# TensorE's program as a two-pass loop of four conditional parts, with six fewer warming products

**Profile.** The page is one execution under the profiler, slowest core; times in us unless marked ns, Lnnn a source line. Parts: engine busy times, 40 slices in busy tenths (PEclk is TensorE's granted clock), DMA queues, the critical chain, the costliest instruction groups (busy, mean ns, idle before and its releaser), DMA issues.

```text
span 125.3 us, 2443 instructions; the slowest of 8 cores (120.6 to 125.3 us)
## 1 busy us (share of the span) xinstructions
PE 108.4 (87%) x921; PEld 84.3 (67%) x921; DVE 81.0 (65%) x194; ACT 72.0 (57%) x116; POOL 71.4 (57%) x61
## 2 busy tenths in 40 slices
PE   0099889999999989999993999919997999999990
PEld 0099764878988866766662677718844788988870
DVE  2698425899559645997761575734489799990022
ACT  2970767593588799896992589996056000302000
POOL 8994125499998894466999997449908000000000
PEclk9999999999999999999999599996899999999999
DMA  3999999999991000003999999999982000000011
GB/s 58 194 320 316 306 343 304 246 309 235 324 219 38 0 0 3 0 0 77 234 321 245 320 317 325 313 314 269 265 285 90 0 5 0 0 0 0 0 42 42
DMA packets 13255, 20.92 MB, mean 167 GB/s; under 512 B 1542, under 2 KB 4870, under 8 KB 13244
## 3 DMA queue, kind: packets, MB, share of 16 engines
q1 hardware_dynamic: 13088, 20.62, 56.5%
q10 hardware_dynamic: 156, 0.14, 0.4%
HBM read 20.50 MB, written 0.26 MB: 166 GB/s over the span
## 4 chain that ended last, share of the span: by engine, by line
PE 55%; DVE 17%; ACT 11%; issue 8%; DMA 4%; POOL 2%; ACTq 0%; DVEq 0%
PE ps L1511 10%; PE ps L1333 5%; PE ps L1273 5%; PE ps L348 4%; PE ps L1366 4%; PE ps L1303 4%; PE ps L350 4%; PE ps L349 4%; DMA bias_raw<-in_qkv_b 4%; DVE wq_lo L848 3%; POOL rot L468 2%; PE ps L1094 2%; ACT wm L571 2%; DVE stats L791 2%; PE ps L1117 2%
## 5 line engine op out<-in xcount | busy, mean ns | idle before, releaser
L462 POOL TENSOR_TENSOR wq_lo<-wq_raw,wq_hi 128x512 fp32r<-128x512 f32 x10 | 15.1, 1524 | 9.5 <-ACT wq_hi L576 9.5
L348 PE MATMUL ps<-wq_hi,h_lo 128*128 128x512 f32 x36 | 15.6, 434 | 0.0
L350 PE MATMUL ps<-wq_hi,h_hi 128*128 128x512 f32 x36 | 14.2, 394 | 0.0
L349 PE MATMUL ps<-wq_lo,h_hi 128*128 128x512 f32 x36 | 14.1, 391 | 0.0
L528 POOL TENSOR_TENSOR w_lo<-w,w_hi_later 128x512 fp32r<-128x512 f32 (+1 forms) x9 | 10.4, 1180 | 5.6 <-ACT w_hi_later L685 5.6
L671 ACT ACTIVATE probs<-ps 128x512 f32<-128x512 f32 (+1 forms) x16 | 11.0, 704 | 4.4 <-PE ps L1309 4.3
L1194 PE MATMUL ps<-silu_pad 128*128 128x128 f32 x46 | 7.9, 344 | 6.1 <-DVE silu_pad L767 6.1
L1333 PE MATMUL ps<-probs,v_sb 128*32 128x96 f32 (+3 forms) x256 | 8.2, 246 | 5.2 <-issue 5.2
L1511 PE MATMUL ps<-w,hid_t 128*128 128x256 f32 x56 | 12.4, 379 | 0.0
L1194 PEld LDWEIGHTS ps<-silu_pad 128*128 128x128 f32 x46 | 7.4, 253 | 6.5 <-DVE silu_pad L767 6.1
L913 DVE CUSTOM_DVE_ANT_0 masked<-ps,mask_late 128x512 bf16<-128x512 f32 x16 | 10.7, 689 | 1.6 <-PE ps L1273 1.5
(11 more groups left out here) (164 smaller groups left out, 272.9 us busy)
## 6 DMA issues: line engine op xcount, KB each, us to landing
wm<-in_wmod SPq DMA_DIRECT2D x4, 1024.0 KB, 13.9
w<-in_w1t SPq DMA_DIRECT2D x3, 1024.0 KB, 14.2
w<-in_w2t SPq DMA_DIRECT2D x3, 1024.0 KB, 16.6
wm<-in_wmod SPq DMA_DIRECT2D x4, 512.0 KB, 9.7
wq_raw<-in_qkv_w SPq DMA_DIRECT2D x2, 1024.0 KB, 12.3
xk<-in_x_keys SPq DMA_DIRECT2D x4, 256.0 KB, 5.3
wq_raw<-in_qkv_w SPq DMA_DIRECT2D x4, 256.0 KB, 9.8
ow<-in_out_w SPq DMA_DIRECT2D x1, 1024.0 KB, 11.5
```

Source lines behind the costliest of these rows:

```text
L348: eng.matmul(out_ap, l_lo, r_hi, start=k == 0, stop=False, skip_group_check=True)
L349: eng.matmul(out_ap, l_hi, r_lo, start=False, stop=False, skip_group_check=True)
L350: mm = eng.matmul(out_ap, l_hi, r_hi, start=False, stop=k == len(lhs) - 1, skip_group_check=True)
L462: pool.tensor_tensor(wq_lo[:, n, k, :], wq_raw[:, n, k, :], wq_hi[:, n, k, :].bitcast(F32), ALU.subtract).then_inc(s_wql_pool, 1)
```

**Old kernel.**

| | before |
|---|---|
| time, median of 3 runs (lowest to highest) | 126.12 us (125.69 to 128.04) |
| the profiled execution's own time | 127.06 us |
| its span on the slowest core (all cores) | 125.3 us (120.6 to 125.3) |
| PE busy | 108.4 us (87%), 921 matmuls |
| DVE, ACT, POOL busy | 81.0, 72.0, 71.4 us |
| chain that ended last | PE 55%, DVE 17%, ACT 11%, issue 8%, DMA 4%, POOL 2% |

**Computes.**

```python
mod = (_silu(c) @ wmod).reshape(2, 6, 1, 512)
sa, ca, ga, sb, cb, gb = mod[:, 0], ..., mod[:, 5]
ga = (2 * (ga >= 0) - 1) * maximum(abs(ga), 0.25)          # gb alike
h = layernorm(x) * (1 + ca) + sa                           # x: 2 x 512 x 512
x = x + ga * attention(h)     # 32 heads of 16, rotary, causal, qkv 512x1536 and out 512x512
h = layernorm(x) * (1 + cb) + sb
# ffn: 1792 units; in each block of 32 only the unit with the largest (h @ c1.T @ c2.T) is kept
x = x + gb * ffn(h)           # relu(w1[idx] . h), then the same rows of w2t, weighed and summed
```

**Modification.** All of TensorE's program is put into one loop of two passes. The body is four parts, each under its own condition `visit > 0`. In the pass with `visit` 0 no part runs, and the sequencer only goes from one condition to the next; in the pass with `visit` 1 all four run, in the order of before. The calls of the attention loop are gathered in a Python helper `quad(g)`, which is unrolled as before. The warming products ahead of the first modulation rows are 12 instead of 18. No other engine's program is touched.

```diff
-WARM = 18
+WARM = 12
...
-            pe.wait_ge(s_silu, 1)
-            keep_warm(WARM, BANK_WARM)
-            mod_rows(0)
...
+            def quad(g):
+                scores_by_key(g, 0)
+                scores_ahead(g, 0)
+                transpose_with_max(g + 1)
...
+            with pe.Fori(0, 2) as visit:
+                with pe.If(visit > 0):
+                    pe.wait_ge(s_silu, 1)
+                    keep_warm(WARM, BANK_WARM)
+                    mod_rows(0)
...
+                    scores_by_query(13)
+                    scores_by_key(0, 1)
+                    for g in range(1, 4):
+                        quad(g)
+                with pe.If(visit > 0):
+                    for g in range(4, QUADS - 1):
+                        quad(g)
+                with pe.If(visit > 0):
+                    transpose_contexts(0)
+                    scores_by_key(QUADS - 1, 0)
...
+                    project(1)
+                    mod_sums(STEPS[SB], range(1, 2))
+                    transpose_context_rows(3)
+                with pe.If(visit > 0):
+                    project(2)
+                    project(3)
...
+                    for half in range(2):
+                        ffn_sums(2, half)
+                        ffn_sums(3, half)
```

More of the change, by code:

```diff
@@ L1194, in keep_warm @@
                     pe.matmul(ps[:, bank, 0:KB * STRIP], silu_cols, silu_cols, start=True, stop=True)
-            pe.wait_ge(s_silu, 1)
-            keep_warm(WARM, BANK_WARM)
-            mod_rows(0)
-            pe.wait_ge(s_sel, 16)
-            keep_warm(3, BANK_WARM)
             def transpose_normalized(j):
@@ L1209, in transpose_normalized @@
                 mm.then_inc(s_lnt, 1)
[L1211 to L1217, removed]
-            V = [unit_of["v", j] for j in range(TB)]
[L1220 to L1249, removed]
+            V = [unit_of["v", j] for j in range(TB)]
             def scores_by_query(w):
@@ L1368, in project @@
                         mm.then_inc(s_o, 1)
[L1372 to L1400, removed]
             def scores_ahead(g, i):
@@ L1408, in _ @@
             LATE = PART_QUADS[0].stop + 1
[L1409 to L1466, removed]
             def units(n, ks=range(KB)):
@@ L1514, in ffn_sums @@
                     mm.then_inc(s_y, 1)
[L1516 to L1536, removed]
+            def quad(g):
+                scores_by_key(g, 0)
+                scores_ahead(g, 0)
+                transpose_with_max(g + 1)
+                if g != LATE:
+                    contexts(g - 1, range(0, 1))
+                scores_ahead(g, 1)
+                scores_by_key(g, 1)
+                scores_ahead(g, 2)
+                if g == LATE:
+                    scores_ahead(g, 3)
+                    contexts(g - 1, range(0, 1))
+                contexts(g - 1, range(1, TB))
+                if g != LATE:
+                    scores_ahead(g, 3)
@@ new lines, in _ @@
+            with pe.Fori(0, 2) as visit:
[3 more added lines that the diff above has]
+                    mod_rows(0)
+                    pe.wait_ge(s_sel, 16)
+                    keep_warm(3, BANK_WARM)
+                    transpose_normalized(0)
+                    mod_sums(0)
+                    for j in range(1, TB):
+                        transpose_normalized(j)
+                    mod_rows(1)
+                    mod_sums(1)
+                    keep_warm(2, BANK_WARM)
+                    qkv(0, range(0, 1))
+                    pe.wait_ge(s_modout, 1)
+                    mod_rows(2)
+                    qkv(1, range(0, 1))
+                    pe.wait_ge(s_modout, 2)
+                    mod_rows(3)
+                    mod_sums(2)
+                    qkv(2, range(0, 1))
+                    mod_sums(3)
+                    for u in range(3):
+                        qkv(u, range(1, 2))
+                    for k in range(2, KB):
+                        qkv(0, range(k, k + 1))
+                        qkv(1, range(k, k + 1))
+                    qkv(2, range(2, KB))
+                    qkv(3)
+                    qkv(4)
+                    transpose_keys(0)
+                    qkv(V[0], range(0, 2))
+                    transpose_keys(1)
+                    qkv(V[1], range(0, 2))
+                    qkv(V[0], range(2, KB))
+                    transpose_keys(2)
+                    qkv(V[1], range(2, KB))
+                    qkv(V[2], range(0, 1))
+                    transpose_keys(3, range(1))
+                    transpose_queries(0)
+                    qkv(V[2], range(1, 2))
+                    qkv(V[2], range(2, 3))
+                    scores_by_query(0)
+                    scores_by_query(1)
+                    qkv(V[2], range(3, KB))
+                    scores_by_query(2)
+                    scores_by_query(3)
+                    transpose_keys(3, range(1, 2))
+                    scores_by_query(4)
+                    transpose_queries(1)
+                    scores_by_query(5)
+                    scores_by_query(6)
+                    transpose_with_max(0)
+                    scores_by_query(7)
+                    qkv(V[3], range(0, 1))
+                    scores_by_query(8)
+                    qkv(V[3], range(1, 2))
+                    scores_by_key(0, 0)
+                    scores_by_query(9)
+                    qkv(V[3], range(2, 3))
+                    scores_by_query(10)
+                    qkv(V[3], range(3, KB))
+                    transpose_with_max(1)
+                    scores_by_query(11)
+                    scores_by_query(12)
+                    pe.wait_ge(s_kc[1], TB)
+                    mod_sums(STEPS[GA])
+                    scores_by_query(13)
[8 more added lines that the diff above has]
+                    scores_by_key(QUADS - 1, 0)
+                    scores_by_key(QUADS - 1, 1)
+                    contexts(QUADS - 2, range(0, 1))
+                    contexts(QUADS - 2, range(1, TB))
+                    transpose_context_rows(0)
+                    transpose_context_rows(1)
+                    transpose_contexts(1)
+                    contexts(QUADS - 1, range(0, 1))
+                    contexts(QUADS - 1, range(1, TB))
+                    mod_sums(STEPS[SB], range(0, 1))
+                    project(0)
+                    transpose_contexts(2)
+                    transpose_context_rows(2)
+                    project(1)
[4 more added lines that the diff above has]
+                    project(3)
+                    mod_rows(STEPS[CB])
+                    mod_rows(STEPS[GB])
+                    mod_sums(STEPS[SB], range(2, KB))
+                    mod_sums(STEPS[CB])
+                    for half in range(2):
+                        pe.wait_ge(s_xn, len(NORM_DVE) + 1 + half)
+                        if half == 1:
+                            pe.wait_ge(s_modout, DONE[SB])
+                        for k in range(half * KB // 2, (half + 1) * KB // 2):
+                            mm = pe.transpose(ps[:, BANKS_LN2[half], k * P:(k + 1) * P], xn2[:, k * P:(k + 1) * P], identf)
+                        mm.then_inc(s_ln2, 1)
+                    mod_sums(STEPS[GB])
+                    for half in range(2):
+                        pe.wait_ge(s_h2[half], 1)
+                    pe.wait_ge(s_c1r, 1)
+                    for k in range(KB):
+                        mm = pe.matmul(ps[:, BANK_R, 0:ROWS], c1_rep[:, k, :, :].rearrange("p n r -> p (n r)"), h2t[:, k, :],
+                                       start=k == 0, stop=k == KB - 1)
+                    mm.then_inc(s_r, 1)
+                    units(0, range(0, 1))
+                    block_scores()
+                    units(0, range(1, KB))
+                    units(1)
+                    units(2, range(0, 3))
+                    transpose_units(0)
+                    units(2, range(3, KB))
+                    transpose_units(1)
+                    units(3)
+                    ffn_sums(0, 0)
+                    ffn_sums(0, 1)
+                    ffn_sums(1, 0, range(0, 2))
+                    transpose_units(2)
+                    transpose_units(3)
+                    ffn_sums(1, 0, range(2, KB))
+                    ffn_sums(1, 1)
+                    for half in range(2):
+                        ffn_sums(2, half)
+                        ffn_sums(3, half)
```

**Predicted.** TensorE was taken to set the pace in the second half of attention, with both stops on the path that sets the end. 126.1 - 5.15 + 0.5 + 0.9 = 122.4 us, range 120.3 to 127.0.

**Effect.** Run time went up by 14.2%.

The kernel after the change takes 144.94 us (median of 4 runs, 142.93 to 151.78) against 127.08 us before in the same comparison: a ratio of 1.142, 95% interval 1.113 to 1.171. It is 14% slower. Some executions, whatever the kernel, show one die at a lower granted clock and take longer, and the ratios and intervals here leave them out, so a ratio is not exactly the quotient of the two medians. The profiled execution took 145.32 us, with a span of 143.5 us against 125.3 us.

A forecast was written before the change was run, and what follows sets the result against it.

The forecast's parts named there:

- The stops are TensorE waiting for its own program: Second half of attention: two stops in context matmuls, 2.26 and 2.89 us, are waits for program blocks behind weight traffic.
- If a block once touched stays on the engine, both stops go: Context matmuls: the first pass touches the late blocks early, removing both stops, 2.26 + 2.89 = 5.15 us.
- The price of the first pass: Kernel start: three or four far blocks at 2.3 to 2.9 us, 7 to 11 us, mostly hidden; 0.5 us counted.
- What was hidden: Kernel start: TensorE idle until 6.1 us and six fewer warming products, about 2 us, hide most of the first pass.
- A loss of 0.9 us of the gain: Behind the stops: GpSimd, busy 8.44 of 12 us on the units' operands, takes back 0.9 us.
- The strongest way to the other side: Fetched blocks don't stay, both stops remain, first pass ends some 3 us late: about 129 us; slower by over 2%: 0.17.

**Why the prediction was wrong.**

The main cause: in the pass that runs no part, TensorE's sequencer jumps over about 1010, 310, 215 and 370 instructions, out of the block of program that it holds, and stands still each time until another has come. The instruction transfers begin at 2.5, 9.9, 16.6 and 23.4 us, so 6.7 to 7.5 us apart, and 3.0 us after the last TensorE goes on. TensorE's first product starts at 26.4 us instead of 6.1 us, and the kernel takes 144.94 us against 127.08 us. With the conditions close together, so that no far jump is left, the same loop takes 127.57 us against 128.45 us (the kernel before on the chip of these runs) and starts at 6.1 us; with the four parts kept and only the skipping pass taken out, 127.31 us against 128.45 us.

- **The stops are TensorE waiting for its own program: right as far as it went.** The prediction read the two stops of before, 2.26 and 2.89 us in the middle of the context matmuls, as late blocks of program. Counted in the compiled program, labels left out, the stops of over a microsecond in the contexts fall ahead of its instructions 956, 1212 or 1468 in the kernel before, after the change and in the variants looked at (within one instruction), though other matmuls stand there in each. These are 256 instructions apart, and 256 instructions of 64 bytes are the 16 KB of one transfer of the instruction queue. In the kernel before, the transfers that go with the two stops begin at 64.8 and 81.8 us, and TensorE goes on at 67.80 and 84.17 us, 3.0 and 2.4 us later.

- **"If a block once touched stays on the engine, both stops go": this step failed.** It was worth 5.15 us, the whole of the gain. The three conditions behind the first stand at the instructions 1014, 1325 and 1539 of the changed program, one in each of the blocks that begin at 956, 1212 and 1468, so the first pass had jumped into just the blocks that were late. All the same the seven transfers of before were made again (12 in all), and the stops were 3.16 + 2.16 = 5.32 us. With the whole program as one part under one condition, where the first pass jumps only to the end, three stops of 1.52, 0.89 and 2.07 us were left. In no run did a block that was touched early spare a later transfer. The Trainium skill, "Runtime: NRT & Kernel Launch", section "Instruction fetch mechanics", speaks of two cache lines, filled strictly in sequence, and says that a taken branch whose target lies outside that window forces a fetch before execution goes on. By that rule, the trace agrees for the jumps forward: jumps within the first block bring no early transfer and no stop, the far jumps bring 2, 4 or 5 early transfers with one, two or four parts, and the transfers of the straight run all come again. For the way back to the head no stop of its own is seen: with one part only one transfer lies ahead of the first product, with four parts only four.

- **The price of the first pass: the term was mis-sized, and it made the result.** The prediction took three or four fetches at 2.3 to 2.9 us, called it an upper estimate, and set 6.1 us of idle time and 2 us of saved warming against them, so that 0.5 us was left. The four jumps took 23.9 us, from the first transfer at 2.5 us to the first product at 26.4 us, so about 6 us each. Of the idle time only the 3.6 us behind 2.5 us could hide any of it, and 20.3 us was left. The six warming products left out gave 1.1 us back (5.24 us for the first run of them against 6.32 us), not 2. The stops of before are a lower bound, not an upper one: they are only what was left of a fetch when the engine had used up the work queued ahead of the boundary (the first stop of before lasted 2.26 us, though the engine went on 3.0 us after the transfer had begun), while in a first pass without any work nothing is queued and the full time shows. With the weight loads held back until the first product a jump still cost 3.2 us, more than either stop of before.

- **What was hidden: right in kind.** TensorE is indeed free until 6.1 us, and one far jump fits in there: with one part instead of four the first product came at 6.2 us and the kernel took 127.23 us against 128.45 us. With two parts, split behind quad 3, it came at 14.1 us and the kernel took 132.25 us against 128.32 us, with four at 26.4 us. Leaving out the six warming products, without any loop, changed nothing that can be seen (128.76 against 128.45 us). In the chain of the kernel before they do not appear: ahead of TensorE's sums at 14.6 us it goes through VectorE's statistics (to 11.0 us) and ScalarE's normalization (12.8 to 14.3 us), while the first 18 warming products end at 12.4 us.

- **A loss of 0.9 us of the gain, since GpSimd is busy with the operands of the units behind the stops: never tested**, as no stop went away.

- **The strongest way to the other side, that fetched blocks don't stay and the first pass runs past the idle time, was named, but at 129 us.** It had the stops remain and the jumps reach past the first product by 3 us; they reached past it by 20 us. The mechanism stood in the text; its size was taken from the same wrong row.

What stays open: why a block that was touched is not kept; which block each early transfer brings (four parts make five of them, two parts four, one part two), by what the weight loads stretch a stop from 3.2 to 6.7 us, and why the span behind the first product is about 1 us shorter than the warming products explain (0.6 us of it lies ahead of the first q, k, v product).

**What to carry to other kernels.**

A program read ahead of its use by jumping into it is not kept: look whether the instruction queue makes fewer transfers later, and if it does not, the jumps are pure loss. Price a far jump by the whole time of a fetch (here 3.2 us with idle DMA engines, 6.7 to 7.5 us beneath full weight loads) and not by the stops seen in straight code, where queued work hides most of it. Before wrapping a program in control flow, count the jumps that leave the present block and set them against the time for which the engine has nothing to do at that place; here one fitted, two did not.

**What the runs showed of the hardware.**

Straight code is not free of fetching either: at boundaries of 256 instructions TensorE stopped two or three times in the second half of attention, for up to 3.2 us, with the DMA engines 0.95 to 1.0 busy there. Branches within the present block cost nothing that shows: five of them, in a loop of two passes, left the first product at 6.07 us, where it had been at 6.08. The Trainium skill, "Advanced Engine Details and Errata", section "Control Flow Timing", gives about 108 ns for a compare-and-branch; no row here resolves a single one, since those of the first pass lie in the wait for silu. A block of program, 16 KB, took about 3.2 us from one jump to the next with nothing else moving. Its transfer was about 1.0 us of that (four took 1.6% of 16 engines over 16 us), so about two thirds of a fetch is not transfer. And what the weight loads add seems to lie ahead of a transfer, not in it: from the beginning of the last transfer to the first product it was 3.0 us both in the change (23.4 to 26.4 us, the weight loads running out at 25 us) and with the loads held back (13.0 to 16.0 us), and at most 3.5 us with one part (2.7 to 6.2 us, the DMA engines 0.98 busy from 2 to 6 us). With two parts it was 4.1 us, so this is a reading and not shown.
